# A two-layer graph network on eight cores: VectorE's sums kept in PSUM, merged first loads, a new order

### What does this kernel compute?

```python
q, k, v = x @ Wq.T, x @ Wk.T, x @ Wv.T
rel = adj.T * (q @ k.T)
rel = rel / norm(rel, axis=2)
x1 = layernorm(x + rel @ v)
q, k, v = heads(x1 @ w_qkv)                  # 8 heads of 32
p = softmax(where(adj == 0, -inf, q @ k.T * scale))
o = (p @ v) @ w_proj + b_proj
ln = (o - mean(o)) * rsqrt(var(o) + 1e-5) * gamma + beta
out = layernorm(x1 + o + ln)
```

### What does the change do?

- Layer 0: the sum x + rel v is written into its PSUM bank instead of `act`; statistics and the normalised x1 are made from there.
- Layer 1: the centred output is written over the projection in PSUM instead of into an SBUF tile (`og`), after the residual has read it. The last pair's final sum also stays in PSUM.
- Loads: xT 0 and wv0T come as two loads with rows of 2 KB instead of four with rows of 1 KB; xT 1 and the adjacency come as one.
- TensorE: the two fillers go, and half of the first values' product stands in their place, the other half after the first u; warm-up is six products instead of seven.
- The bias is split by GpSimd instead of VectorE. GpSimd also splits m (VectorE before), ScalarE rounds xT 1 to 3, and VectorE makes the remainders of wv0, xT 1 and xT 3.
- All five orders, the banks and who takes the transposed probabilities are new.

```diff
-    WARM_UP = 7
-    FILL = 2
+    WARM_UP = 6
...
+        def y1_at(p, s):
+            return projected(p, s) if (p, s) in VECTOR_MAKES_X2 else act[p][:, s]
+
+        def layer0(p, s):
+            return bank[o0_bank[p]][:, s * D:(s + 1) * D]
...
             for c in range(C):
-                load(xT_sb[0][:, c], f"xT0_{c}", xT0_loaded[c])
-            for c in range(C):
-                load(wv0T_sb[:, c], f"wv0T_{c}", wv0T_loaded[c])
-            load_xT(1)
-            load(adj_sb[:], "adj", adj_loaded)
-            load_xT(2)
+                load(xw0_sb[:, c], f"xw0_{c}", xw0_loaded[c])
+            load(xT1_adj_sb[:], "xT1_adj", xT_loaded[1])
+            load(xT_sb[2][:], "xT2", xT_loaded[2])
...
@@ gpsimd
+            def split_bias_hi():
+                pool.wait_ge(bias_loaded, DMA)
+                rounded(bias_hi[:], bias_rows[:, 0]).then_inc(bias_hi_done, 1)
+
+            def split_bias_lo():
+
+                pool.wait_ge(bias_hi_done, 1)
+                pool.wait_ge(pool_consts, 7)
+                remainder(flat3(bias_split[0:33]), bias_rows[:, 1], bias_hi[:]).then_inc(bias_split_done, 1)
+
+            def split_m_hi():
+                for a in range(C):
+                    pool.wait_ge(m_taken[a], 1)
+                rounded(m_hi[:], m_sb[:]).then_inc(m_hi_done, 1)
+
+            def split_m_lo():
+                pool.wait_ge(m_hi_done, 1)
+                remainder(m_lo[:], m_sb[:], m_hi[:]).then_inc(m_lo_done, 1)
...
-            constants(); split_xT_lo(1); split_xT_hi(2); split_wv0_lo(); relation_norm(0); x1_deviation(0)
-            split_xT_hi(3); relation_norm(1); split_xT_lo(3); relation_norm(2); x1_deviation(1); x1_deviation(2)
+            constants(); split_m_hi(); split_m_lo(); split_xT_lo(2); relation_norm(0); x1_deviation(0)
+            relation_norm(1); x1_deviation(1); relation_norm(2); x1_deviation(2); split_wp_lo(); add_beta(0)
...
@@ scalar
-            take_m(1); take_u(0); take_v0(0); take_u(1); sum_squares(0); take_u(2); take_v0(1); split_wqk_hi()
+            take_m(0); take_m(1); split_xT_hi(1); split_xT_hi(2); take_u(0); take_v0_first(0); take_v0_first(1)
+            sum_squares(0); split_xT_hi(3); split_wqk_hi(); take_v0(1); split_wp_hi(); take_u(2); sum_squares(1)
...
@@ vector
-                    last = nc.vector.scalar_tensor_tensor(act[p][:, s], bank[o0_bank[p]][:, s * D:(s + 1) * D],
-                                                          rnorm[p][:, s:s + 1], act[p][:, s], ALU.mult, ALU.add)
+                    last = nc.vector.scalar_tensor_tensor(layer0(p, s), layer0(p, s), rnorm[p][:, s:s + 1], act[p][:, s],
+                                                          ALU.mult, ALU.add)
...
-                    last = nc.vector.bn_stats(stats[0][p][:, s, 0:6], act[p][:, s])
+                    last = nc.vector.bn_stats(stats[0][p][:, s, 0:6], layer0(p, s))
...
-                nc.vector.scalar_tensor_tensor(og[p][:, s], projected(p, s), mean_var[1][p][:, s, 0:1],
+                dve.wait_ge(residual_done[s], p + 1)
+                nc.vector.scalar_tensor_tensor(projected(p, s), projected(p, s), mean_var[1][p][:, s, 0:1],
                                                gamma_bc, ALU.subtract, ALU.mult).then_inc(og_done[s], 1)
...
-                nc.vector.scalar_tensor_tensor(act[p][:, s], og[p][:, s], rstd[1][p][:, s:s + 1], act[p][:, s],
+                nc.vector.scalar_tensor_tensor(y1_at(p, s), projected(p, s), rstd[1][p][:, s:s + 1], act[p][:, s],
                                                ALU.mult, ALU.add).then_inc(y1_done[s], 1)
...
-            zero(); take_m(0); split_xT_hi(1); split_m_hi(); make_mask(); split_m_lo(); split_wv0_hi()
-            mask_relations(0); split_xT_lo(2); add_layer0(0); mask_relations(1); statistics0(0); mean_variance0(0)
+            zero(); split_wv0_hi(); split_wv0_lo(); split_xT_lo(1); mask_relations(0); take_u(1); add_layer0(0)
+            mask_relations(1); statistics0(0); mean_variance0(0); make_x1(0); split_wqk_lo(); split_x1T_lo(0)
...
@@ tensor
-            warm_up(); make_m(0, 0); make_m(0, 1); make_m(1, 0); make_m(1, 1); fill(); project_u(0); values0(0)
-            relations(0); project_u(1); transpose_relations(0); layer0_out(0); relations(1)
+            warm_up(); make_m(0, 0); make_m(0, 1); make_m(1, 0); make_m(1, 1); values0_first(); project_u(0)
+            values0_second(); relations(0); project_u(1, (v0_first_taken[1], 1)); transpose_relations(0)
```

More of the change, by code:

```diff
@@ L53, in gnn_two_layer_kernel @@
         w0_sb = sb("w0_sb", [128, C, 2 * D])
-        wv0T_sb = sb("wv0T_sb", [128, C, D])
+        xw0_sb = sb("xw0_sb", [128, C, S * N + D])
+        wv0T_sb = xw0_sb[:, :, S * N:S * N + D]
         wqkv_sb = sb("wqkv_sb", [128, C, 3 * D])
         wproj_sb = sb("wproj_sb", [128, C, D])
-        adj_sb = sb("adj_sb", [N, N])
-        bias_rows = sb("bias_rows", [2, D])
-        bias_hi2 = sb("bias_hi2", [2, D], f32r)
+        xT1_adj_sb = sb("xT1_adj_sb", [128, C * S * N + N])
+        adj_sb = xT1_adj_sb[:, C * S * N:C * S * N + N]
+        bias_rows = sb("bias_rows", [33, 2, S * D])
+        bias_hi = sb("bias_hi", [33, S * D], f32r)
         bias_split = sb("bias_split", [128, S, D], f32r)
-        minus_ones = sb("minus_ones", [128, N], f32r)
+        bias_signs = sb("bias_signs", [128, N], f32r)
         vectors = sb("vectors", [128, 2, D])
@@ L82, in gnn_two_layer_kernel @@
         x1b = sb_pairs("x1b", [N, S, D])
-        xT_sb = sb_pairs("xT_sb", [128, C, S, N])
+        xT_sb = [xw0_sb[:, :, 0:S * N].rearrange("p c (s n) -> p c s n", s=S),
+                 xT1_adj_sb[:, 0:C * S * N].rearrange("p (c s n) -> p c s n", c=C, s=S)]
+        xT_sb += [sb(f"xT_sb{p}", [128, C, S, N]) for p in range(2, PAIRS)]
         xT_hi = sb_pairs("xT_hi", [128, C, S, N], f32r)
@@ L114, in gnn_two_layer_kernel @@
         warm_up_bank = 0
[L115 to L133, removed]
+        v0_first_bank = (3, 4)
+        v0_bank = (None, 4, 5, 2)
+        u_bank = (2, 4, 2, 7)
+        rel_bank = (2, 4, 1, 2)
+        relT_bank = (2, 1, 1, 3)
+        o0_bank = (3, 2, 5, 3)
+        x1T_bank = (3, 2, 5, 5)
+        q_bank = (4, 7, 6, 4)
+        k_bank = (3, 2, 5, 5)
+        v1_bank = (2, 5, 2, 6)
+        oT_bank = (5, 4, 7)
+        pr_bank = (5, 2, 7)
+        last_oT_bank = (5, 6)
+        last_pr_bank = (5, 7)
+        score_bank = ((4, 1, 3, 6), (4, 7, 6, 0), (2, 6, 4, 7), (6, 2, 1, 0))
+        pT_bank = ((0, 0, 3, 1), (2, 4, 4, 3), (7, 4, 3, 1), (6, 1, 5, 5))
+        SCALAR_TAKES_PT = ((0, 1), (0, 2), (1, 2), (1, 3), (1, 1), (2, 2), (2, 1), (2, 3), (2, 0), (3, 1), (3,
+                           2), (3, 0), (3, 3))
+        VECTOR_TAKES_PT = ((0, 0), (0, 3), (1, 0))
+        POOL_NORMALISES = ((0, 0), (0, 3), (0, 1), (0, 2), (1, 0), (1, 2), (1, 3), (1, 1), (2, 0), (2, 1), (2,
                            2), (2, 3), (3, 2), (3, 1), (3, 0), (3, 3))
         VECTOR_NORMALISES = ()
-        X2_ON_VECTOR = ((3, 0), (3, 1))
+        SCALAR_MAKES_X2 = ((0, 1), (0, 0), (1, 0), (1, 1), (2, 0), (2, 1))
+        VECTOR_MAKES_X2 = ((3, 0), (3, 1))
         wqk0_loaded = sems("wqk0_loaded", C)
-        wv0T_loaded = sems("wv0T_loaded", C)
-        xT0_loaded = sems("xT0_loaded", C)
-        adj_loaded = sem("adj_loaded")
+        xw0_loaded = sems("xw0_loaded", C)
         wqkv_loaded = sem("wqkv_loaded")
@@ L171, in gnn_two_layer_kernel @@
         m_made = sems("m_made", C)
+        v0_first_made = sem("v0_first_made")
         v0_made = sem("v0_made")
@@ L188, in gnn_two_layer_kernel @@
         m_taken = sems("m_taken", C)
-        v0_taken = sems("v0_taken", PAIRS)
+        v0_taken = [None] + sems("v0_taken", LAST)
+        v0_first_taken = sems("v0_first_taken", S)
         u_taken = sems("u_taken", PAIRS)
@@ L217, in gnn_two_layer_kernel @@
         y1_done = sems("y1_done", S)
-        x2_done = sems("x2_done", S)
-        last_x2_done = sems("last_x2_done", S)
+        x2_by_scalar = sem("x2_by_scalar")
+        x2_by_vector = sem("x2_by_vector")
+        x2_done = {**counted(x2_by_scalar, SCALAR_MAKES_X2), **counted(x2_by_vector, VECTOR_MAKES_X2)}
         stats0_done = sem("stats0_done")
@@ L260, in _ @@
             for c in range(C):
-                load(xT_sb[0][:, c], f"xT0_{c}", xT0_loaded[c])
-            for c in range(C):
-                load(wv0T_sb[:, c], f"wv0T_{c}", wv0T_loaded[c])
-            load_xT(1)
-            load(adj_sb[:], "adj", adj_loaded)
-            load_xT(2)
+                load(xw0_sb[:, c], f"xw0_{c}", xw0_loaded[c])
+            load(xT1_adj_sb[:], "xT1_adj", xT_loaded[1])
+            load(xT_sb[2][:], "xT2", xT_loaded[2])
             load_x(0)
             load(wqkv_sb[:], "w_qkv", wqkv_loaded)
-            load_xT(3)
+            load(xT_sb[3][:], "xT3", xT_loaded[3])
             load_x(1)
@@ L275, in _ @@
             load_x(3)
[L277 to L281, removed]
+            for p, s in ((0, 1), (0, 0), (1, 0), (1, 1), (2, 0), (2, 1), (3, 0), (3, 1)):
```

(115 more changed lines are left out.)

116 lines of the change are left out of this document (32 added, 84 removed).

### Where does the old version spend its time?

The page is one execution under the profiler, slowest core; times in us unless marked ns, Lnnn a source line. Parts: engine busy times, 40 slices in busy tenths (PEclk is TensorE's granted clock), DMA queues, the critical chain, the costliest instruction groups (busy, mean ns, idle before and its releaser), DMA issues.

```text
span 80.2 us, 2054 instructions; the slowest of 8 cores (79.7 to 80.2 us)
## 1 busy us (share of the span) xinstructions
PE 70.1 (87%) x690; PEld 62.7 (78%) x690; DVE 63.6 (79%) x264; ACT 51.1 (64%) x193; POOL 47.1 (59%) x68
## 2 busy tenths in 40 slices
PE   4999997999999999999999999999999999666000
PEld 1475897999989999998999999889899898544000
DVE  1002199475969879998999999969999999999970
ACT  6001140505970483999999999999799995585300
POOL 6100085325392709974928458596679896797750
PEclk9999999999999999999999999999999999999995
DMA  1887999950000000000000000000000001014113
GB/s 16 294 151 206 284 330 299 342 204 8 0 0 0 0 0 12 4 0 0 0 0 8 0 0 0 4 12 0 0 0 4 8 0 65 0 53 141 68 65 131
DMA packets 3614, 5.43 MB, mean 68 GB/s; under 512 B 402, under 2 KB 2068, under 8 KB 3604
## 3 DMA queue, kind: packets, MB, share of 16 engines
q1 hardware_dynamic: 3604, 5.31, 21.8%
HBM read 4.26 MB, written 1.05 MB: 66 GB/s over the span
## 4 chain that ended last, share of the span: by engine, by line
PE 51%; DVE 21%; DMA 8%; POOL 7%; issue 6%; SPq 3%; POOLq 1%; DVEq 0%
PE bank L703 29%; DMA xT_sb<-packed 8%; POOL rstd L337 6%; PE bank L858 6%; DVE act L654 5%; PE bank L807 5%; DVE bank L618 4%; DVE stats_sb L573 4%; PE bank L866 3%; PE bank L693 3%; SPq L250 3%; PE bank L817 2%; POOL offset L357 2%; DVE m_lo L473 1%; DVE act L638 1%
## 5 line engine op out<-in xcount | busy, mean ns | idle before, releaser
L436 ACT ACTIVATE prob<-bank,nmax 128x128 f32<-128x128 f32 x64 | 23.2, 430 | 0.1
L369 POOL TENSOR_TENSOR prob<-prob,rinv 128x512 f32<-128x512 f32 x16 | 17.0, 1076 | 6.4 <-DVE rinv L624 6.4
L618 DVE CUSTOM_DVE_ANT_0 bank<-bank,mask_sb 128x128 f32<-128x128 f32 x64 | 16.3, 321 | 1.1 <-PE bank L858 1.0
L436 ACT ACTIVATION_READ_ACCUMULATOR prob<-bank,nmax 128x1 f32 x64 | 16.9, 268 | 0.0
L337 POOL TENSOR_TENSOR rstd<-mean_var,mhalf_c 128x1 f32<-128x1 f32 (+1 forms) x20 | 11.5, 581 | 8.9 <-DVE mean_var L556 5.8
L618 DVE DVE_READ_ACCUMULATOR2_ANT nmax<- 128x1 f32 x64 | 8.9, 139 | 0.0
L866 PE MATMUL bank<-ident,prob 128*128 128x128 f32 x64 | 8.6, 276 | 0.1
L443 ACT COPY prob<-bank 128x512 f32<-128x512 f32 x14 | 7.7, 610 | 0.9 <-PE bank L866 0.9
L866 PEld LDWEIGHTS bank<-ident,prob 128*128 128x128 f32 x64 | 7.0, 141 | 0.8 <-issue 0.3
L295 POOL TENSOR_TENSOR xT_lo<-xT_sb,xT_hi 128x512 fp32r<-128x512 f32 x2 | 2.6, 1322 | 8.0 <-DVE xT_hi L518 8.0
L703 PE MATMUL bank<-x1T_hi,wqk_hi 128*128 128x256 f32 x32 | 6.9, 296 | 0.0
(11 more groups left out here) (108 smaller groups left out, 192.0 us busy)
## 6 DMA issues: line engine op xcount, KB each, us to landing
act<-packed SPq DMA_DIRECT2D x4, 256.0 KB, 8.9
out<-act SPq DMA_DIRECT2D x8, 128.0 KB, 1.9
xT_sb<-packed SPq DMA_DIRECT2D x3, 256.0 KB, 6.6
wqkv_sb<-packed SPq DMA_DIRECT2D x1, 768.0 KB, 8.5
w_sb<-packed SPq DMA_DIRECT2D x2, 256.0 KB, 3.1
xT_sb<-packed SPq DMA_DIRECT2D x2, 128.0 KB, 4.1
wv0T_sb<-packed SPq DMA_DIRECT2D x2, 128.0 KB, 5.4
vectors<-packed SPq DMA_DIRECT2D x1, 256.0 KB, 9.4
```

What stands on the lines that cost most here:

```text
L369: nc.gpsimd.tensor_tensor(prob[p][:, r], prob[p][:, r], rinv[p][:, r].unsqueeze(2).to_broadcast([N, J, N]), ALU.mult).then_inc(prob_by_poo ...
L436: last = nc.scalar.activation(prob[p][:, r, j], bank[score_bank[p][r]][:, j * N:(j + 1) * N], ACT.Exp, bias=nmax[p][:, r, j:j + 1], scale= ...
L618: last = nc.vector.tensor_tensor_reduce(out=score, in0=score, in1=mask_sb[:], scale=1.0, scalar=LARGEST, op0=ALU.add, op1=ALU.min, accum_o ...
```

### What were the times without the change?

| | before |
|---|---|
| time, median of 3 (lowest to highest) | 81.58 us (81.57 to 88.89) |
| profiled execution, its own time | 82.0 us |
| its span, slowest core (all cores) | 80.2 us (79.7 to 80.2) |
| TensorE busy | 70.1 us (87%) |
| VectorE busy | 63.6 us (79%) |
| ScalarE busy | 51.1 us (64%) |
| GpSimd busy | 47.1 us (59%) |
| granted TensorE clock, mean of a core | 0.972 to 0.992 |

### What happened to the run time?

New time over old: 0.9924, so faster.

The changed kernel takes 81.12 us (median of 20 executions); the comparison with the kernel before gives a ratio of 0.9924, 95% interval 0.9898 to 0.9951. Of 81.58 us that is 0.62 us less (0.40 to 0.83). Executions in which some cores had a lower granted clock are left out of all ratios here. The profiled execution took 81.27 us; its slowest core has a span of 79.4 us, against 80.2 us before.

The account below looks back on a forecast made before the run. TensorE was taken to bound the kernel from 12.79 to 53.66 us, then VectorE to 74.00. Savings of 1.6 (sums) and 0.3 (head) less 0.5 (order, waits) took 1.4 us off 81.58: 80.2 us, range 78.9 to 81.6.

Parts of the forecast that it names:

- the 1.6 us that VectorE saves in layer 1's second sums: Tail, line 654: eight sums reading PSUM at about 0.48 us make 3.8 us instead of 5.4, nearly all on the path.
- The long sums: Line 654, two SBUF operands: median 486 ns, longest 1260; the pair at 60.75 us, 1.52 us long, waits while GpSimd normalises.
- Head: 0.3 us forecast: Before TensorE's block: two issues fewer land xT 1 0.5 to 0.9 us earlier; the block begins perhaps 0.3 us earlier.
- ScalarE rounds xT 2 ahead of the copy of u 0: Head: limits the block's gain to 0.3 us; in the slower case, waiting for xT 2 starts it 1 us late.
- The 0.5 us set aside for order and new waits: Whole kernel: the new order, and centring that now waits for the residual, were let cost 0.5 us.

### Why the gain was less than half of the one forecast

The forecast was 80.2 us, 1.4 us less than 81.58; the time fell by 0.62 us (ratio 0.9924).

The main cause of the measured outcome: VectorE no longer holds the last stage. The stretch from the last pair's attention on TensorE to the last projection's first statistics on VectorE fell from 3.16 to 2.41 us on all cores, and no other piece moved by more than 0.15 us on the slowest. 2.41 us is what TensorE and ScalarE take themselves for that attention, its copy and the projection; it was the same 2.41 us with only the sum in PSUM and with everything but it, and the attention comes when TensorE's long unbroken stretch of products, its block, lets it. Put in alone, layer 1's second sum in PSUM gave 0.9898 (0.9866 to 0.9930), with the same 2.41 us. What layer 0's sum in PSUM brings by itself was not tested.

**The step that failed:** the 1.6 us that VectorE saves in layer 1's second sums were counted in full, as "nearly all between 53.66 and 76 us and so on the path". The saving came as forecast, from 5.4 to 3.7 us. The chain of waits of the kernel before does run through VectorE from 53.66 us on, but TensorE's path lay close behind it and took over: in the changed kernel the chain runs through TensorE and ScalarE's copies until 71.79 us. With the second sum in PSUM alone, the way from the start of TensorE's block to VectorE's end fell from 65.20 to 64.29 us, 0.91 us instead of 1.6 (0.83 us by the ratio). The rest of the change took 0.13 us of it back (64.42 us in the changed kernel), and the block started 0.10 us later on the slowest core: 0.68 us in all.

In the kernel before, VectorE had been busy 20.26 of 20.34 us from 53.66 us on, and this was taken for a bound. Beside it stood TensorE's 18.19, and of the 2.15 us it lacked, 0.77 and 0.79 us were two waits for ScalarE near its end. Five products of zeros in the middle of TensorE's block, 0.92 us by the trace, made the changed kernel 0.98 us slower: TensorE has no slack there.

**The chain in the last stretch was not seen.** ScalarE had a normalisation of pair 0 queued ahead of the copy that TensorE needed, and waited 1.05 us for GpSimd's offset, which followed statistics that VectorE made late because of its long sums. Putting ScalarE's copy first, alone, gave 0.9987 (0.9956 to 1.0019): TensorE's projection started 0.74 us sooner, but VectorE was not there either. Shorter sums remove both at once. They also let GpSimd's last normalisation end earlier, for which TensorE had waited: this brought 0.31 us ahead of the attention with the sum in PSUM alone, and 0.15 us net in the changed kernel.

**The long sums: half right.** They were rightly read as the cost of two SBUF operands while GpSimd normalises: 0.44 to 0.49 us otherwise, 0.63 to 1.26 us when they start under a running normalisation. The Trainium skill, in "SBUF — State Buffer", section "SBUF: two separate sides", says that VectorE with two SBUF inputs and a GpSimd operation that reads SBUF contend for one port pair, which the first holds for its whole instruction. These traces agree: the sum is long only when a normalisation is running as it starts, it then ends 0.28 us after that normalisation, and with an operand in PSUM it is at most 0.48 us beside the same one. What was missed is that the order decides whether they meet. With the sum back in SBUF and the rest of the change kept, the kernel took 0.9944 (0.9922 to 0.9966); only the first of two pairs of sums met normalisations (1.65 us for the pair), where before the second did too (1.80 us instead of 0.93), and the stretch was 2.41 us all the same. The two gains overlap instead of adding up.

**Head: 0.3 us forecast, nothing found.** Two issues of loads fewer ahead of xT 1 were to bring it in 0.5 to 0.9 us sooner. It was rounded at 9.26 us instead of 9.40 on average, and at 10.21 instead of 9.72 on the slowest core. Three profiles with the separate loads average 9.02 to 9.40 us, five with the merged ones 9.19 to 9.32. The latest core, which sets the time, starts its block at 12.79 us before and 12.89 us after. These are single executions whose landings scatter, but no sign of the 0.5 us is left, so the issues did not hold the load; what did was not measured by itself. With the merged loads alone the cores at full clock were no faster. That ScalarE rounds xT 2 ahead of the copy of u 0 was seen as a cost; moving it behind brought the mean start from 12.17 to 11.88 us, and by time it was not told apart.

**The 0.5 us set aside for order and new waits** was put too high. Against the kernel with the sum in PSUM alone, the changed one needs 56.48 instead of 56.32 us for the block and 5.53 instead of 5.56 us at the end: the rest of the change, order and other waits, costs about 0.13 us.

### What carries over to other kernels?

When two engines are both nearly full, ask of each what it would do if the other were faster; a product of zeros put into one of them, and the distance between two fixed events on all cores, tell which sets the pace. Two partial cures for one stall don't add up: look for the time at which the next engine stands ready, and take no more than that. On a program whose start scatters between cores, the latest core's landing counts and not the mean.

### What did the runs show of the hardware that was not expected?

The distance between two events inside the kernel is the same to 0.03 us on all eight cores (56.46 to 56.49 us from block to attention in the changed kernel), while the start of that block scatters by 1.2 us (11.71 to 12.89 us) with the loads.

How long a colliding sum takes depends on when it starts. In the kernel before:

```profile
65.23 1.04 POOL L369 TENSOR_TENSOR prob<-prob,rinv 128x512 f32<-128x512 f32 x1
...
65.92 0.63 DVE L654 SCALAR_TENSOR_TENSOR act<-v_sb,rstd,act 128x256 f32<-128x256 f32 x1
```

The sum ends at 66.55 us, 0.28 us after the normalisation that ran when it started (66.27). The two sums of 1.26 and 1.25 us started earlier under theirs, and they too end 0.28 us after it: 62.28 after 62.00, and 67.73 after 67.45. The sum of 1.17 us in the changed kernel with the sum back in SBUF ends at 62.25 us, 0.28 after 61.97.

GpSimd pays for a collision too: two normalisations took 2.44 us beside the two-operand sums and 2.04 us when the sums read PSUM. This reached TensorE: counted from the start of its block, it began to read the last pair's normalised values 0.31 us later with the two-operand sums (54.81 us) than with the sums from PSUM alone (54.50 us).
